# Gated attention block on one core: the feed-forward input split by GpSimd and transposed by DMA, three gate and up banks, a tail of four tiles

### What is the reference?

```python
def ffn(x, w_gate, w_up, w_down):          # weights already scaled by 1/127
    gate = jnp.einsum('bsd,hd->bsh', x, wg)
    up = jnp.einsum('bsd,hd->bsh', x, wu)
    h = jax.nn.silu(gate) * up
    return jnp.einsum('bsh,dh->bsd', h, wd)

x = x + jnp.tanh(g_xattn[0]) * xattn(_layernorm(x), ctx_1024, ...)
x = x + jnp.tanh(g_ffn[0]) * ffn(_layernorm(x), w_gate, w_up, w_down)
```

### What was edited?

The feed-forward loops are written out (no `Fori`). GpSimd scales the reciprocal deviation by 1024, copies the normalised rows to fp16 and subtracts to get the low part, both with rows on the partitions, in one buffer `x16`. One DMA of 512 KB for each chunk then transposes both parts into `xt` (two buffers). The PSUM banks of the transposes go to gate and up, three each. VectorE computes statistics and normalises two chunks ahead rather than one. The last chunk's down product goes to four banks, one a tile, with a residual and a store for each tile.

```diff
+FFN_BANKS = 3
+    x16 = f_sb("x16", [P, 2, TILES, DIM], F16)
+    xt = f_sb("xt", [P, 2, 2, TILES, DT, P], F16)
+    last_bank = [*down_bank, gate_bank[0], up_bank[0]]
         @block.sync
+            def transpose_x(n):
+                sp.wait_ge(x_split, n)
+                if n >= 3:
+                    sp.wait_ge(up_psum, HT * (n - 1))
+                sp.dma_start(xt[:, n % 2].rearrange("q i t k n -> q (i t k) n"),
+                             x16[:].rearrange("q i t d -> q (i t d)"), transpose=True).then_inc(xt_ready, 16)
+            transpose_x(1)
+            for c in range(CHUNKS):
+                if c:
+                    sp.wait_ge(y_done, 2 * c)
+                    store(TILES * (c - 1), TILES)
+                if c + 2 < CHUNKS:
+                    transpose_x(c + 2)
+            for i in range(TILES):
+                sp.wait_ge(last_done, i + 1)
+                store(TILES * LAST + i, 1)
         @block.gpsimd
+            for n in range(1, CHUNKS):
+                pool.wait_ge(stats_done, n)
+                pool.tensor_scalar(var_eps[:], mean_var[:, :, 1], EPS, 1.0 / (X_SCALE * X_SCALE),
+                                   ALU.add, ALU.mult).then_inc(pool_step, 1)
+                pool.wait_ge(pool_step, 2 * n - 1)
+                pool.tensor_tensor(rstd[:], var_eps[:], minus_half[:], ALU.pow).then_inc(pool_step, 1)
+                pool.wait_ge(normed, n)
+                if n >= 2:
+                    pool.wait_ge(xt_ready, 16 * (n - 1))
+                pool.tensor_copy(x16[:, 0], xh[:]).then_inc(x_high, 1)
+                pool.wait_ge(x_high, n)
+                pool.tensor_tensor(x16[:, 1], xh[:], x16[:, 0], ALU.subtract).then_inc(x_split, 1)
         @block.scalar
-            def x_high(n, parity):
-                for t in range(DT):
-                    act.activation(xt_hi[:, parity, t, :], xt_bank[t][:, :], ACT.Copy, scale=X_SCALE).then_inc(xt_hi_done, 1)
         @block.vector
-            def x_low(n, parity):
-                for t in range(DT):
-                    dve.scalar_tensor_tensor(xt_lo[:, parity, t, :], xt_bank[t][:, :], X_SCALE, xt_hi[:, parity, t, :],
-                                             ALU.mult, ALU.subtract).then_inc(xt_lo_done, 1)
             dve.wait_ge(gate_ready, 1)
             chunk_stats(1)
+            chunk_norm(1)
...
+                    if h == 0 and c + 2 < CHUNKS:
+                        chunk_stats(c + 2)
+                    if h == 2 and c + 2 < CHUNKS:
+                        chunk_norm(c + 2)
+                    if h in (3, 4) and c:
+                        residual(c - 1, h - 3)
...
+            for i in range(TILES):
+                dve.wait_ge(last_psum, i + 1)
+                row = x_sb[:, TILES * LAST + i, :]
+                dve.scalar_tensor_tensor(row, last_bank[i][:, 0:DIM], out_gate[:, 0:1], row,
+                                         ALU.mult, ALU.add).then_inc(last_done, 1)
         @block.tensor
-            def x_transposes(n):
-                    for i in range(TILES):
-                        last = pe.transpose(xt_bank[t][:, P * i:P * i + P], xh[:, i, P * t:P * t + P], ident[:])
+            def moving(c, part, k):
+                if c == 0:
+                    return (xt_hi, xt_lo)[part][:, 0, k, :]
+                return xt[:, c % 2, part, :, k, :]
...
+            for c in range(CHUNKS):
+                if c:
+                    pe.wait_ge(xt_ready, 16 * c)
+                for h in range(HT):
+                    gate_up(c, h)
+                    if h in (1, 2) and c:
+                        down(c - 1, h - 1)
+            for i in range(TILES):
+                last_down(i)
```

More of the change, by code:

```diff
@@ L116, in flamingo_block @@
             with ExitStack() as ffn_stack:
-                feed_forward_narrow(nc, ffn_stack, sb, sem, out_rows, x_sb, ident, ffn_gate, w_gu16, w_d16,
-                                    stats, mean_var, var_eps, eps, minus_half, rstd, xh, xt_hi, xt_lo)
+                feed_forward_narrow(nc, ffn_stack, sb, sem, out_rows, x_sb, ffn_gate, w_gu16, w_d16,
+                                    stats, mean_var, var_eps, minus_half, rstd, xh, xt_hi, xt_lo)
         with nc.Else():
@@ L1326, in _, with feed_forward_narrow @@
             loop(pe, chunk)
-def feed_forward_narrow(nc, st, sb, sem, out_rows, x_sb, ident, ffn_gate, w_gu, w_d, stats, mean_var,
-                        var_eps, eps, minus_half, rstd, xh, xt_hi, xt_lo):
+def feed_forward_narrow(nc, st, sb, sem, out_rows, x_sb, ffn_gate, w_gu, w_d, stats, mean_var,
+                        var_eps, minus_half, rstd, xh, xt_hi, xt_lo):
     def f_sb(name, shape, dtype=F32):
@@ L1339, in feed_forward_narrow @@
     waiter = f_sb("waiter", [P, 1])
-    silu = f_sb("silu", [P, 2, CHUNK])
+    x16 = f_sb("x16", [P, 2, TILES, DIM], F16)
+    xt = f_sb("xt", [P, 2, 2, TILES, DT, P], F16)
+    silu = f_sb("silu", [P, FFN_BANKS, CHUNK])
     hidden = f_sb("hidden", [P, 2, CHUNK])
@@ L1347, in bank @@
         return st.enter_context(nc.psum_tensor("n_" + name, [P, 512], F32))
-    xt_bank = [bank(f"xt_bank{i}") for i in range(2)]
-    gate_bank = [bank(f"gate_bank{i}") for i in range(2)]
-    up_bank = [bank(f"up_bank{i}") for i in range(2)]
+    gate_bank = [bank(f"gate_bank{i}") for i in range(FFN_BANKS)]
+    up_bank = [bank(f"up_bank{i}") for i in range(FFN_BANKS)]
     down_bank = [bank(f"down_bank{i}") for i in range(2)]
+    last_bank = [*down_bank, gate_bank[0], up_bank[0]]
     gate_ready = f_sem("gate_ready")
@@ L1358, in feed_forward_narrow @@
     normed = f_sem("normed")
-    xt_psum = f_sem("xt_psum")
-    xt_hi_done = f_sem("xt_hi_done")
-    xt_lo_done = f_sem("xt_lo_done")
+    x_high = f_sem("x_high")
+    x_split = f_sem("x_split")
+    xt_ready = f_sem("xt_ready")
     gate_psum = f_sem("gate_psum")
@@ L1369, in feed_forward_narrow @@
     y_done = f_sem("y_done")
+    last_psum = f_sem("last_psum")
+    last_done = f_sem("last_done")
     stored = f_sem("stored")
[L1373 to L1385, removed]
+    LAST = CHUNKS - 1
     with nc.Block() as block:
@@ L1390, in _ @@
         def _(sp):
[L1391 to L1399, removed]
@@ L1400, in _, with store @@
-            sp.wait_ge(stored, 16 * (CHUNKS + 1))
+            def transpose_x(n):
[4 more added lines that the diff above has]
+                             x16[:].rearrange("q i t d -> q (i t d)"), transpose=True).then_inc(xt_ready, 16)
+            def store(tile, tiles):
+                sp.dma_start(out_rows[:, tile:tile + tiles, :], x_sb[:, tile:tile + tiles, :]).then_inc(stored, 16)
@@ L1402, in _ @@
+            transpose_x(1)
[8 more added lines that the diff above has]
+                store(TILES * LAST + i, 1)
+            sp.wait_ge(stored, 16 * (LAST + TILES))
         @block.gpsimd
         def _(pool):
-            pool.sem_inc(pool_step, 2)
@@ L1406, in _ @@
-            with pool.Fori(0, CHUNKS - 1) as c:
-                inverse_deviation(pool, c + 1, stats_done, pool_step, var_eps, mean_var, eps, minus_half, rstd)
+            for n in range(1, CHUNKS):
[10 more added lines that the diff above has]
+                pool.tensor_tensor(x16[:, 1], xh[:], x16[:, 0], ALU.subtract).then_inc(x_split, 1)
@@ L1409, in _ @@
         @block.scalar
         def _(act):
-            act.sem_inc(xt_hi_done, DT)
             act.mul(out_gate[:], ffn_gate[:], WEIGHT_SCALE / HIDDEN_SCALE).then_inc(gate_ready, 1)
-            def x_high(n, parity):
-                for t in range(DT):
-                    act.wait_ge(xt_psum, DT * n + t + 1)
-                    if not (isinstance(n, int) and n < 2) and t == 0:
-                        act.wait_ge(up_psum, HT * (n - 1))
-                    act.activation(xt_hi[:, parity, t, :], xt_bank[t][:, :], ACT.Copy, scale=X_SCALE).then_inc(xt_hi_done, 1)
@@ L1424, in high @@
-            def high(c, parity, h):
+            def high(c, h):
                 act.wait_ge(hidden_done, HT * c + h + 1)
-                if h == 0 and not (isinstance(c, int) and c < 2):
+                if h == 0 and c >= 2:
                     act.wait_ge(down_psum, 2 * (c - 1))
-                act.copy(h_hi[:, parity, h, :], hidden[:, h % 2, :]).then_inc(h_hi_done, 1)
-            def chunk(c, parity):
+                act.copy(h_hi[:, c % 2, h, :], hidden[:, h % 2, :]).then_inc(h_hi_done, 1)
@@ L1432, in chunk @@
+            for c in range(CHUNKS):
                 for h in range(HT):
[L1433 to L1436, removed]
+                    use = HT * c + h
+                    act.wait_ge(gate_psum, use + 1)
+                    if use >= FFN_BANKS:
+                        act.wait_ge(hidden_done, use + 1 - FFN_BANKS)
+                    act.activation(silu[:, use % FFN_BANKS, :], gate_bank[use % FFN_BANKS][:, :], ACT.Silu,
@@ L1437, in chunk @@
                                    scale=WEIGHT_SCALE / X_SCALE).then_inc(silu_done, 1)
                     if h >= 1:
[L1439 to L1443, removed]
+                        high(c, h - 1)
```

(121 more changed lines are left out.)

### What did one profiled run look like?

One profiled execution on the slowest core, in us unless ns is written; L12 is line 12 of the kernel. 1 busy time (PEld: TensorE's weight loads), 2 busy tenths in 40 slices (PEclk: granted clock), 3 DMA queues, 4 the chain that ended last, 5 costly groups with the idle time before them and its releaser, 6 DMA issues. The chain is left out here.

```text
span 431.9 us, 8142 instructions
## 1 busy us (share of the span) xinstructions
PE 398.3 (92%) x2374; PEld 213.5 (49%) x2374; DVE 299.4 (69%) x706; ACT 231.4 (54%) x421; POOL 97.7 (23%) x96
## 2 busy tenths in 40 slices
PE   2697889999999999999999999979999999999993
PEld 1363434544534534535446344354656657557553
DVE  5768658768578588587685775247976976976761
ACT  2175466555665675666666556745553453553440
POOL 8619276430600600602404000001101101101000
PEclk9999999999999999999999999998999999999997
DMA  7286595130300400300303100000010110100111
GB/s 212 60 215 138 157 304 198 45 91 24 112 24 1 122 21 23 121 0 33 100 21 103 31 2 1 2 0 2 2 50 0 49 49 0 49 27 21 51 49 52
DMA packets 31623, 27.63 MB, mean 64 GB/s; under 512 B 6176, under 2 KB 31072, under 8 KB 31600
## 3 DMA queue, kind: packets, MB, share of 16 engines
q1 hardware_dynamic: 31456, 27.23, 20.8%
q0 software_dynamic: 144, 0.12, 0.2%
HBM read 16.32 MB, written 9.02 MB: 59 GB/s over the span
## 5 line engine op out<-in xcount | busy, mean ns | idle before, releaser
L607 ACT ACTIVATE probs<-st_bank 103x512 f32<-103x512 f32 (+1 forms) x192 | 104.9, 594 | 41.2 <-PE st_bank L926 40.4
L786 DVE TENSOR_REDUCE neg_max<-mx_bank 128x2 f32<-128x308 f32 x256 | 104.6, 470 | 26.1 <-PE mx_bank L911 25.9
L911 PE MATMUL mx_bank<-k_stack,q_stack 126*128 (+1 forms) x256 | 68.4, 301 | 4.6 <-DMA q_stack<-q_scratch 2.5
L926 PE MATMUL st_bank<-q_stack,k_stack 128*103 128x512 f16 (+1 forms) x192 | 69.2, 388 | 2.5 <-ACT probs L607 2.2
L940 PE MATMUL pv_bank<-probs,v_cur 128*32 128x512 f32 x512 | 68.2, 605 | 0.3 <-ACT probs L607 0.3
L133 POOL TENSOR_TENSOR var_eps<-mean_var,eps 128x4 f32<-128x4 f32 x16 | 3.4, 214 | 275.4 <-DVE mean_var L152 275.4
L1436 ACT ACTIVATE n_silu<-n_gate_bank 128x512 f32<-128x512 f32 x48 | 28.6, 596 | 60.3 <-PE n_gate_bank L1527 60.3
L1487 DVE SCALAR_TENSOR_TENSOR n_hidden<-n_up_bank,n_silu 128x512 f32<-128x512 f32 x48 | 32.8, 683 | 28.1 <-PE n_up_bank L1527 28.0
L911 PEld LDWEIGHTS mx_bank<-k_stack,q_stack 126*128 126x128 f16 x256 | 21.6, 98 | 60.5 <-DVE neg_max L786 41.7
L1541 PE MATMUL n_down_bank<-w_d,n_h_hi 128*128 128x256 f16 x192 | 42.9, 273 | 0.9 <-DVE n_h_lo L1467 0.9
L1541 PE MATMUL n_down_bank<-w_d,n_h_lo 128*128 128x256 f16 x192 | 42.8, 272 | 0.0
(11 more groups left out here) (123 smaller groups left out, 547.9 us busy)
## 6 DMA issues: line engine op xcount, KB each, us to landing
q_stack<-q_scratch SPq DMA_DIRECT2D x48, 128.0 KB, 2.7
out_dram<-x_sb SPq DMA_DIRECT2D x7, 512.0 KB, 2.9
x_sb<-in_x_dram SPq DMA_DIRECT2D x1, 2560.0 KB, 10.8
q_scratch<-q_hi SPq DMA_DIRECT2D x16, 128.0 KB, 1.7
q_scratch<-q_lo SPq DMA_DIRECT2D x16, 128.0 KB, 2.4
v_cur<-v_all SPq DMA_DIRECT2D x16, 112.0 KB, 2.3
x_sb<-in_x_dram SPq DMA_DIRECT2D x3, 512.0 KB, 5.2
ctx<-in_ctx_t_dram SPq DMA_DIRECT2D x4, 308.0 KB, 4.7
```

The source lines that it names most:

```text
L607: act.activation(probs[0:n, i % (2 * ST_PER_GROUP), :], st_bank[i % 2][0:n, :], ACT.Exp, scale=EXP_SCALE).then_inc(exp_done, 1)
L786: dve.tensor_reduce(neg_max[:, t, 2 * p:2 * p + 2], mx_bank[m % 3][:, 0:PAIR_KEYS].rearrange("q (r k) -> q r k", r=2), AX.X, ALU.max, nega ...
L911: pe.matmul(mx_bank[m % 3][:, 0:PAIR_KEYS], q_stack[0:MAX_ROW, parity, p, P * t:P * t + P], k_stack[0:MAX_ROW, p // HALF_PAIRS, b, p % HAL ...
L926: pe.matmul(st_bank[i % 2][0:m, :], k_stack[:, p // HALF_PAIRS, b, p % HALF_PAIRS, ROWS * tile:ROWS * tile + m], q_stack[:, parity, p, :], ...
```

### How long did it take before?

| | before |
|---|---|
| time, median of 3 runs | 432.04 us (431.79 to 434.29) |
| profiled execution: own time / span | 433.53 us / 431.9 us |
| granted TensorE clock, mean | 0.987 |
| TensorE matmuls, busy | 398.3 us (92%) |
| VectorE, busy | 299.4 us (69%) |
| ScalarE, busy | 231.4 us (54%) |
| GpSimd, busy | 97.7 us (23%) |
| busy from 335 to 355 us: TensorE / VectorE / ScalarE / GpSimd | 20.00 / 16.45 / 9.76 / 1.21 us |

### Faster or slower?

Run time went down by 0.85%.

The changed kernel takes 428.38 us (median of 10 runs, 427.29 to 430.23) where the kernel before, run beside it, takes 432.05 us: the ratio is 0.9915, with a 95% interval from 0.9892 to 0.9937. That is 3.7 us less (0.85%); 426.0 us was predicted, 6.0 us less. The measured time lies within the predicted range (423.5 to 433.0 us), but the change is one "within 1%", which had been given a chance of 0.19.

What follows compares the result with a forecast made beforehand. From about 290 us to the end TensorE was taken to bound the kernel. The terms were 432.0 - 6.8 (transposes) - 0.7 (end) + 1.5 (chunk 1's wait) = 426.0 us, range 423.5 to 433.0 us.

Steps and rivals of the forecast that it cites:

- within 1%: Outcome class for the whole kernel's time: a change of at most 1% either way, given a chance of 0.19.
- TensorE's transposes: Feed-forward chunks 1 to 7: removing fp32 transposes of 0.87 or 1.01 us each from TensorE's chain saves 6.8 us.
- the sum: Whole kernel: 432.0 us less 6.8 for transposes, less 0.7 at the end, plus 1.5 for chunk 1's wait: 426.0 us.
- The first hand-over: Before chunk 1: GpSimd's split done at 299.0 us, transposing DMA allowed 5 us, so TensorE waits 1.5 us once.
- VectorE beside GpSimd: Feed-forward part: the two engines working side by side should be hidden, so no time was added for it.
- The tail: End of the kernel: halving the last residual saves 0.4 us and halving the last store 0.3 us, 0.7 together.
- the third gate and up bank: Gate and up matmuls: an extra PSUM bank removes a wait the chain does not show, worth nothing by itself.

### Why was the prediction right in direction and 2.4 us too low?

**The main cause of the gain: TensorE's transposes left a chain that TensorE bounds.** The prediction put 6.8 us on them (seven chunks, 0.87 to 1.01 us each). With as many fp32 transposes put back into the changed kernel, everything else left as it was, the feed-forward part took 135.30 us and not 129.49 us: 5.8 us. In a steady chunk the term is right for the whole change (15.60 us against 16.61 us before), but 0.13 us of it come from writing the loops out: in the kernel before with its loops written out and nothing else changed, a steady chunk took 16.48 us and the transposes 0.88 to 0.89 us in place of 1.01 us. The transposes put back also lasted 0.87 us each, 6.1 us in all, of which 0.3 us were hidden in the waits of chunk 1.

**The step that failed: the sum took the end of the program for unchanged.** It went 432.0 - 6.8 - 0.7 + 1.5 = 426.0 us and had no term for anything outside the profiled span. The changed kernel takes 3.6 to 4.4 us more than its span, the kernel before 1.5 to 1.9 us: 2.3 us of the 6.1 us by which the span shrank are given back. The cause lies in TensorE's code. The branch for wide weights, which never runs, follows the one that does, and TensorE's jump over it is the longest of the last records, 3.3 to 4.0 us in every kernel that has the branch. With 56 transposes added for TensorE to that unused branch and nothing else changed, the kernel took 426.6 us, 1.6 to 1.7 us more than its span; with as many instructions added to VectorE's part of the branch it stayed at 428.1 us, 3.7 to 4.3 us more than its span; without the branch it took 422.6 us. That the surplus hangs on the place or length of TensorE's code is shown; which place is bad, and what the chip does in those 2.3 us, is not. The Trainium skill, in "Runtime: NRT & Kernel Launch", section "Instruction fetch mechanics", states that instructions are fetched ahead in blocks in sequence, and that a taken branch out of the two blocks at hand must wait for its target to be fetched. The traces agree: within TensorE's jump of 3807 ns one packet of 16 KB passes on the queue of instruction blocks, from 0.89 to 2.37 us after the jump's start, and without the branch there is neither jump nor packet; the jumps of the other engines took 38 to 53 ns.

**The first hand-over was put at 1.5 us and took about 2.5 us, and only half of that where it was looked for.** The prediction had GpSimd's split done at 299.0 us, the data 5 us later, and TensorE waiting 1.5 us once. The split was done at 298.8 us, and chunk 1 started at 303.26 us, 1.3 us after it was due; the median transposing DMA lands in 5.2 us, this first one sooner. But VectorE normalises chunk 1 before the first product of chunk 0, and takes the statistics of chunk 2 (1.32 us) before the second, so that TensorE, with three banks, has to wait for both: the matmuls of the fourth and fifth hidden tile start at 296.12 and 298.48 us where 295.92 and 297.86 us would be due, 0.8 us together. The chain then stays on VectorE to 308 us, and chunk 1 takes 15.93 us and not 15.60 us, 0.3 us more. From chunk 2 on there is none of it.

**VectorE beside GpSimd was said to be hidden; in the steady chunks it is, in chunk 1 not quite.** In each chunk up to the sixth one `h_lo` meets GpSimd's subtraction and ends after it:

```profile
346.56 2.13 POOL L1422 TENSOR_TENSOR n_x<-xh,n_x 128x1024 f16<-128x1024 f32 x1
347.14 0.69 DVE L1492 SCALAR_TENSOR_TENSOR n_hidden<-n_up_bank,n_silu 128x512 f32<-128x512 f32 x1 [1.76 <-PE n_up_bank L1524]
347.75 1.49 DVE L1473 TENSOR_TENSOR n_h_lo<-n_hidden,n_h_hi 128x512 f16<-128x512 f32 x1
```

The operation with two SBUF inputs ends at 349.24 us, 0.55 us after GpSimd's (348.69 us), and takes 1.49 us in place of 0.68 us; the one that reads PSUM and SBUF runs beside it at its usual 0.69 us. Here the 0.8 us cost nothing: TensorE shows no gap in the chunk. In chunk 1, however, one such `h_lo` took 1.80 us (GpSimd subtracted from 304.46 to 306.92 us) and stands in the chain of waits just before the late down product. The Trainium skill, in "SBUF — State Buffer", section "SBUF: two separate sides", states that a VectorE instruction with two SBUF inputs and a GpSimd instruction that reads SBUF exclude each other for whole instructions; the trace agrees, with these numbers.

**The tail was put at 0.7 us.** The last residual went from 0.75 to 0.48 us and the time from its end to TensorE's jump from 2.67 to 2.26 us, together 0.68 us. But the residual of the chunk before, moved one hidden tile later, is in VectorE's way when the last product is due (it starts at 413.26 us, where the last gate and up matmuls end near 413.0 us), and 0.3 us go again. That leaves 0.4 us.

**Not foreseen, on the side of the gain:** in the profiled execution of the kernel before TensorE ran its first feed-forward matmuls at half clock to 294.1 us (granted clock 0.50 from 292 to 294 us). Its chunk 0 took 12.92 us, 12.05 us without the 0.87 us of transposes, where the twelve groups of matmuls last 10.38 us at full clock: the low clock cost 1.7 us. The changed kernel was at 1.00 there. The entry is also 0.47 us shorter, for TensorE no longer waits for VectorE's increments. With that wait put back alone the entry took 0.41 us longer, the time did not rise (428.1 us, 428.5 us without) and the clock stayed at 1.00. TensorE had then idled 2.16 us, and 2.26 us in the two traces in which the clock fell; so why it stayed up is open.

Within the span the forecast agrees in its sum (-6.0 us against -6.1 us in the median span), but partly by luck. From the end of attention to TensorE's jump the profiled executions differ by -6.9 us: -6.8 for the transposes, as forecast; -0.4 at the tail, where -0.7 was forecast; -1.7 for the clock and -0.5 at the entry, of which the forecast had nothing; +2.5 for the first hand-over, which it had at +1.5. What the third gate and up bank is worth was not tried by itself and stays open.

### What carries over to other kernels?

Where one engine fills the chain without a gap, time taken off it comes back nearly whole (5.8 of the 6.1 us that the transposes lasted when they were put back), even when the work that replaces it lasts longer on idle engines and DMAs; look at the first round, where the new pipeline has no lead. Compare time less span before and after, not spans alone: 6.1 us in the span were 3.7 us in the time. A branch that never runs is not free where its code lies between the work and the end: leaving it out was worth about 5.9 us (422.6 against 428.5 us), more than the change.

### What did the runs show of the hardware?

- TensorE's jump over a branch that never runs lasted 3.3 to 4.0 us at the end of the kernel, the other engines' 37 to 53 ns. In TensorE's jump a 16 KB instruction packet started 0.9 to 1.4 us in and took 0.9 to 1.5 us, and 1.3 to 1.5 us more passed to the jump's end.
- The time exceeded the span by 1.5 to 1.9 us or by 3.6 to 4.4 us, by nothing between, and adding code to TensorE's unused branch switched the changed kernel from the one to the other.
- A transposing DMA of 4 x 128 rows in two fp16 parts from SBUF to SBUF landed in 4.3 to 6.8 us, 5.2 us in the median; a store of 512 KB in 3.2 us in the median.
- A piece of 8 fp32 transposes in TensorE's chain took 1.01 us in a loop and 0.88 to 0.89 us with the loop written out.
- A VectorE subtraction of 128x512 with two SBUF inputs took 1.49 us instead of 0.68 us beside a GpSimd subtraction; a VectorE multiplication with one PSUM input took its usual 0.69 us.
- TensorE idled 2.26 us and its clock fell to half (kernel before, also with its loops written out); it idled 2.16 us and the clock stayed (the changed kernel with the entry wait).
